# Context values as one feature-major product on 64-column tiles and two transposes, with the orders of four engines rearranged

## The diff under test

The values of both blocks are computed feature-major: the value weights are the stationary side, 64 columns wide, and block n takes the column tile n * 64 of the array, with 256 tokens moving. The result is copied to `vx_t` (`feature_values`), turned by two transposes (`ctx_value_rows`), and copied again to `vx`. The orders of the engines are rearranged: among others, the copies of the context and of the cross weights stand ahead of `key_parities(0)` on ScalarE, `values(1, 1)` and the second `ctx_keys` stand later on TensorE, and `norm_rstd(0, 3)` stands ahead of `plus_bias(1, 2)` on GpSimd.

```diff
@@ -150,6 +150,7 @@
         rstd = sb("rstd", [P, NB, 3, TP])
         e_max = per_block("e_max", [P, XHEADS])
         vx = sb("vx", [P, NB * TP * XG * XD])
+        vx_t = sb("vx_t", [P, TB])
         vx_by_row = sb("vx_by_row", [P, 2, NB * TP * XG * XD])
         vx_bd = sb("vx_bd", [P, 2, NB, TP, 2, 2, 32])
 
@@ -400,14 +401,21 @@
             def ctx_values():
 
                 landed(eng, "kv_in")
+                landed(eng, "c0_in")
+                landed(eng, "c1_in")
                 tile_done(eng, "rm", 1, 1)
-                for n in range(NB):
-                    landed(eng, f"c{n}_in")
-                    for t in range(TP):
-                        toks = slice(t * P, (t + 1) * P)
-                        at = (n * TP + t) * XG * XD
-                        mm = split_product(value_bank[:, at:at + XG * XD],
-                                           [(cT_in[n][:, kc, toks], kv_raw[:, 1, kc, :]) for kc in range(KC)])
+                for kc in range(KC):
+                    for n in range(NB):
+                        mm = eng.matmul(value_bank[n * SEQ:(n + 1) * SEQ, :], kv_raw[:, 1, kc, :], cT_in[n][:, kc, :],
+                                        start=(kc == 0), stop=(kc == KC - 1), tile_position=(0, n * SEQ))
+                mm.then_inc(S["vt_ps"], 1)
+
+            def ctx_value_rows():
+
+                landed(eng, "ident_in")
+                eng.wait_ge(S["vt_sb"], 1)
+                for t in range(TP):
+                    mm = eng.transpose(value_bank[:, t * P:(t + 1) * P], vx_t[:, t * P:(t + 1) * P], ident[:, :])
                 mm.then_inc(S["vx_ps"], 1)
 
             def weight_means(k):
@@ -569,20 +577,21 @@
             gate_inputs(0)
             gate_inputs(1)
             ret_values(0, 0)
+            ret_values(0, 1)
             values(1, 0)
-            ret_values(0, 1)
-            values(1, 1)
             variances(0)
             ret_scores(1)
             ctx_keys(0)
+            values(1, 1)
             ret_out(0)
+            ctx_values()
             ret_values(1, 0)
             ret_values(1, 1)
-            ctx_values()
             x1_transposes(0)
             variances(1)
+            ctx_value_rows()
+            cross_queries(0)
             ctx_keys(1)
-            cross_queries(0)
             cross_scores(0, 0)
             ret_out(1)
             shift_transposes(0, 0, 0)
@@ -600,11 +609,11 @@
             cross_scores(1, 0)
             shift_transposes(0, 1, 2)
             shift_transposes(0, 1, 3)
+            weight_means(1)
             prob_values(0, 1, 0)
             prob_values(0, 1, 1)
             shift_transposes(1, 0, 0)
             shift_transposes(1, 0, 1)
-            weight_means(1)
             cross_scores(1, 1)
             shift_transposes(1, 0, 2)
             shift_transposes(1, 0, 3)
@@ -739,7 +748,12 @@
 
             def cross_values():
                 done(eng, "vx_ps", 0)
-                copy(vx[:, :], value_bank).then_inc(S["vx_sb"], 1)
+                copy(vx[:, :].rearrange("p (n t d) -> p t n d", n=NB, t=TP),
+                     value_bank.rearrange("p (t n d) -> p t n d", t=TP, n=NB)).then_inc(S["vx_sb"], 1)
+
+            def feature_values():
+                eng.wait_ge(S["vt_ps"], 1)
+                copy(vx_t[:, :], value_bank).then_inc(S["vt_sb"], 1)
 
             def cross_values_spread(h):
 
@@ -814,54 +828,55 @@
             input_high("xT", 1)
             key_query_high(WK)
             gate_weight_high()
+            input_high("cT", 0)
+            input_high("cT", 1)
             value_weight()
-            input_high("cT", 0)
+            cross_query_high()
+            cross_key_high()
             key_parities(0)
             value_parities(0)
             key_parities(1)
-            cross_query_high()
             gate_tanh(0)
             gate_tanh(1)
             eng.preload_act_table_set("natural_log_exp_and_others")
             squares(0)
-            cross_key_high()
-            input_high("cT", 1)
             head_logs(0)
             head_rstd(0)
             weight_signs(0)
-            value_parities(1)
             cross_keys(0, 0)
             cross_keys(0, 1)
+            value_parities(1)
             norm_rstd(0, 1)
             squares(1)
             high_part("x1T", 0)
+            feature_values()
             head_logs(1)
+            head_rstd(1)
             cross_values()
-            head_rstd(1)
             cross_queries(0)
+            weight_signs(1)
+            weight_sizes(0)
+            cross_values_spread(0)
             cross_keys(1, 0)
             cross_keys(1, 1)
-            cross_values_spread(0)
-            weight_sizes(0)
+            cross_values_spread(1)
             exponent(0, 0, 0)
             exponent(0, 0, 1)
-            cross_values_spread(1)
             norm_rstd(1, 1)
             exponent(0, 0, 2)
             exponent(0, 0, 3)
             high_part("x1T", 1)
-            weight_signs(1)
+            weight_sizes(1)
             weight_logs(0, 0)
             cross_queries(1)
+            weight_inverses(0, 0)
             exponent(0, 1, 0)
-            weight_inverses(0, 0)
             exponent(0, 1, 1)
             exponent(0, 1, 2)
             exponent(0, 1, 3)
-            weight_sizes(1)
-            exponent(1, 0, 0)
             weight_logs(0, 1)
             weight_inverses(0, 1)
+            exponent(1, 0, 0)
             exponent(1, 0, 1)
             exponent(1, 0, 2)
             exponent(1, 0, 3)
@@ -1080,17 +1095,16 @@
             sine_term(0, 1)
             gate_weight_low()
             swap_pairs(1, 1)
+            swap_pairs(1, 0)
             sine_term(1, 1)
-            swap_pairs(1, 0)
             sine_term(1, 0)
             key_sum(1)
             decayed(0, 0)
             decayed(0, 1)
             gate_product(0)
+            input_low("cT", 0)
+            gated(0)
             gate_product(1)
-            input_low("cT", 0)
-            input_low("cT", 1)
-            gated(0)
             normed(0)
             decayed(1, 0)
             decayed(1, 1)
@@ -1102,6 +1116,7 @@
             norm_moments(0, 1, 1)
             norm_apply(0, 1, 0)
             norm_apply(0, 1, 1)
+            input_low("cT", 1)
             gated(1)
             low_part("x1T", 0)
             normed(1)
@@ -1130,17 +1145,17 @@
             softmax_shift(1, 0, 0)
             softmax_shift(1, 0, 1)
             ternary(0, 1)
+            normalize(0, 1)
             thresholds(1)
-            normalize(0, 1)
             softmax_max(1, 1, 0)
+            softmax_shift(1, 1, 0)
             softmax_max(1, 1, 1)
-            softmax_shift(1, 1, 0)
             norm_sum(0, 2, 0)
             norm_stats(0, 2, 0)
+            softmax_shift(1, 1, 1)
             norm_sum(0, 2, 1)
+            norm_stats(0, 2, 1)
             norm_moments(0, 2, 0)
-            softmax_shift(1, 1, 1)
-            norm_stats(0, 2, 1)
             norm_moments(0, 2, 1)
             norm_apply(0, 2, 0)
             norm_apply(0, 2, 1)
@@ -1150,10 +1165,10 @@
             ternary(1, 0)
             ternary(1, 1)
             norm_sum(1, 2, 0)
+            norm_sum(1, 2, 1)
             norm_stats(1, 2, 0)
-            norm_sum(1, 2, 1)
+            norm_stats(1, 2, 1)
             gelu_low(1)
-            norm_stats(1, 2, 1)
             norm_moments(1, 2, 0)
             norm_moments(1, 2, 1)
             norm_eps(1, 2)
@@ -1163,19 +1178,19 @@
             gelu_low(3)
             low_part("x2T", 1)
             norm_sum(0, 3, 0)
+            norm_sum(0, 3, 1)
             norm_stats(0, 3, 0)
+            norm_stats(0, 3, 1)
             norm_moments(0, 3, 0)
-            norm_sum(0, 3, 1)
-            norm_stats(0, 3, 1)
             norm_moments(0, 3, 1)
             second_high(0)
             second_low(0)
             second_high(1)
             second_low(1)
             second_high(2)
+            norm_eps(0, 3)
             second_low(2)
             second_high(3)
-            norm_eps(0, 3)
             second_low(3)
             norm_apply(0, 3, 0)
             norm_apply(0, 3, 1)
@@ -1255,16 +1270,16 @@
             gate_times_norm(0)
             cross_key_low()
             gate_times_bias(0)
+            cross_query_low()
             gate_times_norm(1)
-            cross_query_low()
             gate_times_bias(1)
             plus_bias(0, 1)
             plus_bias(0, 2)
             plus_bias(1, 1)
             gelu_low(0)
             norm_rstd(1, 2)
+            norm_rstd(0, 3)
             plus_bias(1, 2)
-            norm_rstd(0, 3)
 
 
 def kernel(x, ctx_2048, L0_attn_W_Q, L0_attn_W_K, L0_attn_W_V, L0_attn_W_G, L0_attn_W_O,
```

More of the change, by code:

```diff
@@ L194, in build @@
             cTh cTl var vl vr yr z o1 a1 st1 ag1 ep1 po1 x1d x1b x1T x1Th x1Tl xq qx
-            kx_ps kx_sb vx_ps vx_sb vd vbd
+            kx_ps kx_sb vt_ps vt_sb vx_ps vx_sb vd vbd
             xs xm xd xt xp pv ln rd od o2 a2 st2 ag2 ep2 po2 x2d x2b x2T x2Th x2Tl
```

## The program it belongs to

```python
# per core: x, ctx are 8 sequences of 64 tokens, 256 features
x = layernorm(x + retention(x))              # 16 heads of 16, gated, group norm
qh = (x @ Wq.T)     # 32 heads of 8
kh = (ctx @ Wk.T)   # 8 groups of 8, each used by 4 heads
vh = (ctx @ Wv.T)   # 8 groups of 8: 64 values per token
attn = softmax(qh @ kh.T / sqrt(8))
x = layernorm(x + (attn @ vh) @ Wfc.T + bfc)
h = gelu(x @ ternary(w1).T + b1)             # 1024 hidden features
x = layernorm(x + h @ ternary(w2).T + b2)
```

## The kernel as it stood

| what | before |
|---|---|
| time, median of 3 runs | 96.94 us (96.58 to 97.12) |
| the profiled execution | 97.5 us, span 95.7 us on core 7 |
| spans of the 8 cores | 93.7 to 95.7 us |
| busy | PE 78.8, DVE 72.9, ACT 57.9, POOL 24.7 us |
| first retention scores start on PE (L357) | 16.48 us |
| first output rows of retention start (L428) | 30.99 us |
| first transposes of x1 start (L271) | 35.81 us |
| first cross scores start on PE (L460) | 40.26 us |
| first exponential of the softmax starts (L767) | 46.08 us |

### Its profile

The page is one execution under the profiler, slowest core; times in us unless marked ns, Lnnn a source line. Parts: engine busy times, 40 slices in busy tenths (PEclk is TensorE's granted clock), DMA queues, the critical chain, the costliest instruction groups (busy, mean ns, idle before and its releaser), DMA issues.

```text
span 95.7 us, 2507 instructions; the slowest of 8 cores (93.7 to 95.7 us)
## 1 busy us (share of the span) xinstructions
PE 78.8 (82%) x1016; PEld 66.3 (69%) x1016; DVE 72.9 (76%) x129; ACT 57.9 (60%) x110; POOL 24.7 (26%) x34
## 2 busy tenths in 40 slices
PE   0199999995798999792997969999699997999910
PEld 0179898994567797661775847877469985999900
DVE  3035999998057975569989999999746997779780
ACT  3254245479279956647988577743939992279240
POOL 7100016504379945000000000000092136500400
PEclk9999999999999999999999999999999999999999
DMA  0989999999400000220000000000000000000033
GB/s 6 285 179 284 300 340 286 270 321 326 140 8 0 7 0 3 55 65 0 0 0 7 0 0 0 7 0 0 0 7 0 0 0 0 0 7 0 0 110 110
DMA packets 5226, 7.47 MB, mean 78 GB/s; under 512 B 1248, under 2 KB 3424, under 8 KB 4960
## 3 DMA queue, kind: packets, MB, share of 16 engines
q1 hardware_dynamic: 4928, 7.06, 25.1%
q10 hardware_dynamic: 288, 0.26, 0.8%
HBM read 6.53 MB, written 0.52 MB: 74 GB/s over the span
## 4 chain that ended last, share of the span: by engine, by line
PE 33%; DVE 29%; DMA 10%; issue 10%; ACT 9%; SPq 3%; POOLq 1%; POOL 1%; ACTq 0%
DVE heads_a L1031 7%; DMA xpos<-in_c_xpos 7%; PE pair L289 6%; PE big L276 5%; PE pair L330 4%; DVE e_max L1020 4%; PE pair L428 4%; DMA vx_by_row<-vx 4%; SPq L221 3%; DVE w1q L1049 2%; PE pair L370 2%; PE pair L271 2%; PE pair L385 2%; PE big L357 2%; PE pair L556 2%
## 5 line engine op out<-in xcount | busy, mean ns | idle before, releaser
L1219 POOL TENSOR_TENSOR x<-x_in,b_sb 128x256 f32<-128x256 f32 x4 | 3.2, 812 | 32.9 <-DVE x_in L1011 32.9
L478 PE MATMUL pair<-ident,heads_a 128*128 128x128 f32 x64 | 8.7, 278 | 2.3 <-issue 1.8
L1020 DVE TENSOR_REDUCE e_max<-big 128x16 f32<-128x1024 f32 x8 | 9.4, 1217 | 1.2 <-PE big L460 1.2
L478 PEld LDWEIGHTS pair<-ident,heads_a 128*128 128x128 f32 x64 | 7.0, 142 | 4.5 <-issue 4.5
L767 ACT ACTIVATE heads_b<-pair 128x512 f32<-128x512 f32 x16 | 8.8, 589 | 1.8 <-PE pair L478 1.8
L1031 DVE TENSOR_TENSOR heads_a<-big,e_max 128x1024 f32<-128x1024 f32 x8 | 9.4, 1210 | 0.0
L556 PE MATMUL pair<-w2q,w_lo 128*128 128x256 f32 x32 | 8.2, 294 | 0.1
L556 PE MATMUL pair<-w2q,w_hi 128*128 128x256 f32 x32 | 7.9, 282 | 0.0
L299 PE MATMUL big<-xT_in,heads_a 128*128 128x256 f32 x8 | 3.8, 650 | 4.4 <-DMA heads_a<-in_wkq 4.4
L276 PE MATMUL big<-T_lo,w1q 128*128 128x256 f32 x32 | 6.7, 292 | 0.0
L556 PEld LDWEIGHTS pair<-w2q,w_lo 128*128 128x128 f32 x32 | 6.1, 190 | 0.5 <-issue 0.3
(11 more groups left out here) (138 smaller groups left out, 214.4 us busy)
## 6 DMA issues: line engine op xcount, KB each, us to landing
w_raw<-in_w SPq DMA_DIRECT2D x2, 1024.0 KB, 11.5
cT_in<-in_ct SPq DMA_DIRECT2D x2, 256.0 KB, 6.3
x_in<-in_x SPq DMA_DIRECT2D x2, 256.0 KB, 10.0
out<-x_b SPq DMA_DIRECT2D x4, 128.0 KB, 1.7
heads_a<-in_wkq ACTq DMA_DIRECT2D x2, 128.0 KB, 3.8
xT_in<-in_xt SPq DMA_DIRECT2D x2, 128.0 KB, 3.6
heads_a<-in_wkq SPq DMA_DIRECT2D x1, 256.0 KB, 4.7
xT_in<-in_xt SPq DMA_DIRECT2D x1, 256.0 KB, 6.0
```

Of the source, the lines that this page charges most:

```text
L478: mm = eng.transpose(turn_bank[r % 2][:, q // 2, q % 2 * P:(q % 2 + 1) * P], flat[:, (4 * r + q) * P:(4 * r + q + 1) * P], ident[:, :])
L1020: eng.tensor_reduce(e_max[n][:, heads], score_rows(half), AX.X, ALU.max).then_inc(S["xm"], 1)
```

## Timing with the edit

The kernel now needs 2.0% more time.

The changed kernel takes 99.53 us (median of 5 runs, 98.45 to 101.8), the kernel before 97.12 us in the same session (96.58 to 97.92). The ratio is 1.0203, with a 95% interval of 1.0129 to 1.0278: slower, by about 2%. In the profiled execution, which took 99.44 us, cores 4, 6 and 7 show a mean clock of 0.970 to 0.973 and the others 0.986 or more.

What follows compares the result with a forecast made beforehand. Bounds: TensorE up to the cross scores, VectorE through the softmax, the values' transfers and ScalarE behind them for the exponentials' start. Gains, mostly cross scores 0.35 us earlier, gave 96.94 - 0.35 = 96.6 us, range 95.8 to 97.8.

Steps and rivals of the forecast that it cites:

- late key parities: ScalarE, block 0: key parities start near 16.6 us instead of 14.32, behind the cross weights; first scores about 1.5 us later.
- The delay taken up by a stop of 1.71 us in TensorE: TensorE, values of block 1: a 1.71 us stop without a profiled wait absorbs the first scores' delay of about 1.5 us.
- Variances of block 0 given 1 us by half of the values moved behind them: TensorE: variances placed directly behind half of the values give back about 1 us.
- Output rows 0.4 us and cross scores 0.35 us earlier: TensorE: output rows start 0.4 us earlier and the cross scores 0.35 us earlier.
- The product itself: TensorE, product of the values: 1.0 us instead of 2.00, plus 0.35 us for two transposes; worth little by itself.
- The second copy of the values leaving near 38.3 us, the first exponential near 46.2 us, as before: ScalarE: second copy behind the x1T copy and logs; transfers land near 43.75 us again, so the first exponential stays.
- The last norm given back by GpSimd's bias: End of the kernel: the later bias addition on GpSimd takes back most of the earlier last norm's gain.
- The other side: The 1.71 us stop moves with TensorE; late key parities cost cross scores 0.4 to 0.8 us: 97.6 us; slower 0.28.

## Review

### Why the prediction was wrong

The prediction was 96.6 us, with a range to 97.8; measured were 99.53 us, a ratio of 1.0203. The main cause is the new order of ScalarE's list: the copies of the context and the cross weights, put ahead of the value weight and the key parities, wait for transfers that on the slowest core land at 14.4 to 17 us. With ScalarE's old order alone put back in the changed kernel, the ratio fell from 1.0203 to 1.0044 (1.0009 to 1.0078); with the new order alone put into the kernel before, it rose to 1.0263 (1.0196 to 1.0331). With only the value weight's copy put ahead again it stayed at 1.0208. The forecast had named late key parities, and took their delay as absorbed: that is the step that failed.

- **The late key parities, forecast near 16.6 us, the first retention scores 1.5 us later: the mechanism was seen, the size missed on the slowest core.** In the mean the parities started at 16.52 us and the scores 1.78 us later than before (18.07 - 16.29), but on the slowest core the parities started at 17.34 us and the scores 3.3 us later (19.81 against 16.48). Two terms were left out. The value weight's copy stood behind the same transfers, so the values started at 16.67 us instead of 14.58. And behind 2.03 us of idle TensorE the granted clock was 0.59, between its levels of 1.2 and 2.4 GHz, and the values took 3.21 instead of 1.97 us. The Trainium skill (Advanced Engine Details and Errata, Clock Domains) says that the array's clock is gated to 1.2 GHz when it is idle; this core agrees, while another core stood 2.29 us and kept 1.00, and four cores of the kernel before were granted 0.81 to 0.87 from 16.6 to 22.2 us with TensorE busy throughout.
- **The delay taken up by a stop of 1.71 us in TensorE: this step failed, as it was read from one core.** That stop was on the slowest core of before and, with 0.88 us, on one other; on the other six none is shown in those products. On the slowest core the stop was indeed gone with the change: its delay was 3.70 us at the retention's products with the values (25.18 against 21.48) and 1.18 us at the variances (27.90 against 26.72), from ahead of which half of the values had gone. But the delay was over twice the 1.5 us forecast, and 2.22 us of it were there again at the output rows (33.21 against 30.99), behind that half of the values. The other seven cores have a new stop of 0.63 to 1.53 us, in the retention's products with the values (L371), 43 rows behind their first. Core 5, which had none before:

```profile
23.33 0.86 PE L371 MATMUL pair<-heads_a,v_kx 128*32 128x64 f32 x43
25.11 0.53 PE L371 MATMUL pair<-heads_a,v_kx 128*32 128x64 f32 x21 [0.92 <-issue]
25.57 1.09 PE L331 MATMUL pair<-w_values,xT_in 128*64 128x128 f32 x16
```

The profile shows nothing that TensorE waited for there. Instead of slack that takes up a delay, the delay met a stop of its own on these seven. Over the 8 cores the first scores start 1.78 us later (18.07 - 16.29), and 1.42 us of that reach the cross scores (40.54 - 39.12); on the slowest core 1.97 us do (42.23 - 40.26), and these are the difference of the spans, 2.0 us.
- **Variances of block 0 given 1 us by half of the values moved behind them: wrong.** They wait for ScalarE's squares, which wait for a table load that ends at 24.5 us. With ScalarE's old order restored in the changed kernel the variances came 0.17 us earlier in the mean (25.51 - 25.34). The table load came 0.86 us later than before, since VectorE's changed list lets its sum for the keys of block 1 meet GpSimd's sum for the queries: the key sum takes 1.67 us instead of 0.69, and what VectorE does behind it starts 0.96 us later in the mean. The values that were moved behind the variances then stood ahead of the output rows.
- **Output rows 0.4 us and cross scores 0.35 us earlier: wrong in sign.** With ScalarE's old order restored the cross scores were still 0.59 us later than before (39.71 - 39.12). VectorE's last addition of the retention output, which the output rows wait for, took 1.67 us instead of 0.85 beside GpSimd's subtraction for the low part of the cross query weights; with that low part moved back as well the addition took 0.85 us and the cross scores started 0.33 us earlier (39.71 - 39.38). The Trainium skill (SBUF — State Buffer, Who interferes with whom) says that a VectorE instruction with both inputs in SBUF contends with a GpSimd instruction that reads SBUF; the addition is such a one, and the trace agrees. How much it costs differs by what it meets: beside GpSimd's multiplication of the gate, which also reads SBUF, the same addition took 0.85 us. In the changed kernel itself it took 1.67 us on one core only; on the slowest core the subtraction met the multiplication ahead of it, 1.47 us instead of 0.69.
- **The product itself: right.** It was estimated at 1.0 us and took 1.08, the two transposes at 0.35 and took 0.41. It was also right that this is worth little by itself: the x1 transposes of the changed kernel stood 0.47 us for VectorE's norm, and with ScalarE's old order restored the way from the output rows to them was 0.25 us shorter than before in the mean (4.56 against 4.81), where the product alone was 0.92 us shorter (2.00 - 1.08).
- **The second copy of the values leaving near 38.3 us, the first exponential near 46.2 us, as before: missed.** On the slowest core they came at 40.59 and 48.25 us. Most of that is the delay from ahead, but not all: in the mean the first exponential started 5.60 us behind the first cross scores before (44.72 - 39.12) and 6.01 in the changed kernel (46.55 - 40.54).
- **The last norm given back by GpSimd's bias: right.** In the changed kernel, core 7, VectorE and under it GpSimd:

```profile
91.09 1.57 DVE L1026 TENSOR_SCALAR x_b<-x_b,bn,rstd 128x256 f32<-128x256 f32 x2
92.61 0.42 DVE L1004 TENSOR_TENSOR x_b<-pair,x 128x256 f32<-128x256 f32 x1
```

```profile
90.62 1.88 POOL L1234 TENSOR_TENSOR x<-x_in,b_sb 128x256 f32<-128x256 f32 x2
```

The norm of block 0 no longer waits for the power, but its two tiles take 1.57 us beside the bias (0.74 before), and the last sum starts at 92.61 us, when the bias is there. From the cross scores to the end nothing was gained: 55.5 against 55.4 us.
- **The other side: named, at 97.6 us, but with too small a price.** It had the late key parities reach the cross scores with 0.4 to 0.8 us. The mean was 1.42 us and the slowest core had 1.97; the value weight and the clock were missing from the sum.

### What to carry to other kernels

A copy that is moved up on an engine with an ordered list must be checked against the landing time of its own input, and then everything behind it must be listed, not only the first step that catches the eye. A stop on one core is no slack to count on: look at it on all cores before a delay is set off against it. Two instructions that meet on VectorE and GpSimd can both take longer than alone, so a reordering that brings them together has a price of its own. A step taken from ahead of another frees time only if that other step wasn't waiting for a different engine already.

### What was not expected of the hardware

- The granted clock fell on core 7 after 2.03 us without products but not on core 5 after 2.29 us. With the value weight alone put first, behind idle stretches of 0.55 to 1.95 us, it fell on four of eight cores from 19.8 to 22.2 us; with 12 products of about 0.13 us each (1.60 us together) in the wait, on none. In the kernel before it was 0.81 to 0.87 on four cores from 16.6 to 22.2 us with no idle stretch in it. So idle time alone doesn't tell whether it falls.
- In products with no wait TensorE stopped for 0.63 to 1.53 us at the same place on seven cores of the changed kernel, and not at all there with 24 more instructions (12 products and their weight loads) ahead. The core without the stop is the one whose clock had fallen; with the value weight alone put first the four cores without it are the four whose clock fell. What it waits for is open; no run isolated it.
- GpSimd's subtraction over 512 elements held VectorE's addition of two SBUF operands up by 0.82 us (1.67 - 0.85), on all 8 cores of the changed kernel with ScalarE's old order. GpSimd's addition over 512 elements did the same to VectorE's key sum, 1.64 to 1.67 us instead of 0.69, on all 8 cores of all five kernels with the changed list of VectorE, and took 1.65 to 1.68 itself, against 1.27 in the kernel before.
